# Remainders of x on VectorE alone, ownership masks and gates sooner, and tile 2 turned raw with its mean taken off in PSUM

## The diff under test

Four things change. The remainders of tiles 2 and 3 are made by `x_lower` on VectorE, at the head of iterations 1 and 2, and `x_rest`, `x_lower_act` and the copy `ident_r` go. `own_in_extra` (4 small VectorE instructions) moves from iteration 1 to ahead of the statistics of tile 0; `gates_by_pass` (3 small ones) moves from iteration 2 to ahead of the statistics of tile 1. Tile 2 is turned raw at the same place on TensorE as before and gets its mean taken off by two full 32-bit products, so it is not centred by ScalarE.

```diff
-    LOWER_ON_PE = range(2, 4)
-    CENTRE_IN = {0: (2,), 1: (3,), 2: (4,), 3: (5,), 4: (6, 7)}
-    TURN_IN = CENTRE_IN
+    CENTRE_IN = {1: (3,), 2: (4,), 3: (5,), 4: (6, 7)}
+    TURN_IN = {0: (2,), **CENTRE_IN}
-    REST_AHEAD_IN = (1,)
-    TURNED_RAW = 2
+    TURNED_RAW = 3
...
-            sc.activation(ident_r[:], ident[:], ACT.Copy).then_inc(ident_r_done, 1)
...
-            def x_lower_act(t):
-                sc.wait_ge(x_rest_done, t - LOWER_ON_PE[0] + 1)
-                sc.activation(xT[:, t, 1].rearrange("p c n -> p (c n)"), ps_turned_of(t)[:, 0:D], ACT.Copy,
-                              scale=-1.0).then_inc(xT_lo_done, 1)
...
-            def x_rest(t):
-
-                pe.wait_ge(xT_hi_done, t + 1)
-                pe.matmul(ps_turned_of(t)[:, 0:D], ident_r[:], xT[:, t, 0].rearrange("p c n -> p (c n)"), start=False, stop=True,
-                          skip_group_check=True).then_inc(x_rest_done, 1)
...
-                if i in REST_AHEAD_IN:
-                    for t in TURN_IN[i - 1]:
-                        x_rest(t)
                 if a_pass(i - 1):
                     turn_a(i - 1)
-                if i not in REST_AHEAD_IN:
-                    for t in TURN_IN.get(i - 1, ()):
-                        if t in LOWER_ON_PE:
-                            x_rest(t)
...
                 for t in TURN_IN.get(i, ()):
-                    turn_x(t)
+                    if t < TURNED_RAW:
+                        turn_raw_x(t)
+                        take_mean_off(t)
+                    else:
+                        turn_x(t)
...
+            own_in_extra()
             measure(0)
             aggregate(0)
             add_eps(0)
+            gates_by_pass()
             measure(1)
...
                 for t in TURN_IN.get(i - 1, ()):
-                    if t not in LOWER_ON_PE:
-                        x_lower(t)
+                    x_lower(t)
...
                 if i == 1:
                     add_eps(3)
-                    own_in_extra()
...
-                if i == 2:
-                    gates_by_pass()
```

More of the change, by code:

```diff
@@ L106, in build_block @@
         neg_ident = sb("neg_ident", [P, P], F32R)
-        ident_r = sb("ident_r", [P, P], F32R)
         ones_bf = sb("ones_bf", [P, P], BF16)
@@ L235, in build_block @@
         neg_ident_done = sem("neg_ident_done")
-        ident_r_done = sem("ident_r_done")
         gates_done = sem("gates_done")
@@ L280, in build_block @@
         xT_hi_done = sem("xT_hi_done")
-        x_rest_done = sem("x_rest_done")
         xT_lo_done = sem("xT_lo_done")
@@ L599, in _ @@
                     centre(t)
-                if i in REST_AHEAD_IN:
-                    for t in turned:
-                        x_lower_act(t)
                 if a_pass(i):
@@ L646, in ctx_rest @@
                     pe.wait_ge(neg_ident_done, 1)
-                    pe.wait_ge(ident_r_done, 1)
                 pe.wait_ge(ctx_hi_done, e + 1)
```

## The program it belongs to

```python
h  = layernorm(x)
for e in range(4):                       # the token id picks one of 4 experts
    y_e = (silu(h @ Wc[e].T) * (h @ Wc[e].T)) @ Wc[e].T
x1 = x + tanh(g_xattn) * y_of_its_expert
n  = layernorm(x1)
g  = argmax(n @ router_W.T)              # 8 low-rank experts
out = x1 + tanh(g_ffn) * (n @ W_base.T + b_base + 2.0 * (n @ A[g].T) @ Bw[g].T)
```

## Where the time went without the edit

| | |
|---|---|
| time, median of 3 runs | 60.52 us (60.51 to 60.73) |
| the profiled execution | 60.43 us |
| its span in the profile | 58.7 us |
| PE (TensorE) busy | 49.2 us (84%) |
| DVE (VectorE) busy | 42.0 us (72%) |
| ACT (ScalarE) busy | 37.4 us (64%) |
| POOL (GpSimd) busy | 36.8 us (63%) |
| 13 to 15 us: PE, DVE, ACT busy of 2.00 | 1.83, 1.54, 1.83 |
| 17 to 19 us: PE, DVE, ACT busy of 2.00 | 2.00, 1.93, 1.49 |
| 19 to 21 us: PE, DVE, ACT busy of 2.00 | 1.93, 1.88, 1.81 |

### Profiler output for the unedited kernel

How to read it: one execution, slowest core, us unless ns; L and a number is a source line. 1 busy time by engine, 2 the same in 40 slices (tenths; PEclk the granted TensorE clock), 3 DMA queues, 4 the chain that set the end, 5 groups by cost and what they waited for, 6 DMA issues and landing times.

```text
span 58.7 us, 1273 instructions
## 1 busy us (share of the span) xinstructions
PE 49.2 (84%) x330; PEld 40.7 (69%) x331; DVE 42.0 (72%) x159; ACT 37.4 (64%) x113; POOL 36.8 (63%) x67
## 2 busy tenths in 40 slices
PE   0999999999989999899999999999999999553000
PEld 0144663797779978789998967999999999332000
DVE  3279785287979999876877788649999999953000
ACT  4448589148976969959695555999889886110000
POOL 5914676797881607399553009997678786986600
PEclk9999999999999999999999999999999999999965
DMA  0369722442322158400000000000002230222220
GB/s 0 23 118 322 256 84 70 115 87 92 70 109 70 36 60 208 161 24 6 0 0 11 0 0 6 0 0 0 0 0 89 84 106 6 89 89 89 89 89 0
DMA packets 4952, 3.90 MB, mean 66 GB/s; under 512 B 2889, under 2 KB 4433, under 8 KB 4945
## 3 DMA queue, kind: packets, MB, share of 16 engines
q0 software_dynamic: 768, 2.10, 11.6%
q1 hardware_dynamic: 3888, 1.72, 11.4%
q10 hardware_dynamic: 288, 0.00, 0.2%
HBM read 2.77 MB, written 1.05 MB: 65 GB/s over the span
## 4 chain that ended last, share of the span: by engine, by line
PE 52%; DVE 13%; POOL 12%; issue 8%; DMA 6%; ACT 1%; DVEq 0%
PE ps_ffn L792 7%; PE ps_y L750 7%; DMA xs<-in_x,row_of 6%; PE ps_h L750 6%; PE ps_aT L672 6%; POOL out_x L454 6%; POOL xs L394 5%; PE ps_hmT L750 5%; PE ps_ffn L750 5%; PE ps_ffn L805 2%; DVE in_slot L922 2%; PE ps_xT L792 2%; PE ps_h L792 2%; PE ps_x1T L672 1%; DVE act L1022 1%
## 5 line engine op out<-in xcount | busy, mean ns | idle before, releaser
L394 POOL DMA_INDIRECT xs<-in_x,row_of x8 | 8.0, 997 | 3.1 <-issue 1.9
L454 POOL DMA_INDIRECT out_x<-res,row_of x8 | 8.1, 1012 | 2.9 <-DVE res L1068 1.7
L446 POOL TENSOR_TENSOR res<-xs,bias 128x256 f32<-128x256 f32 x8 | 5.7, 741 | 4.4 <-DVE xs L1041 4.4
L750 PE MATMUL ps_h<-ctx_hi,xT 128*128 (+1 forms) x24 | 5.7, 300 | 0.2 <-issue 0.2
L992 DVE BATCH_NORM_STATS2 stat<-xs 128x6 f32<-128x256 f32 x8 | 3.4, 422 | 2.4 <-DMA xs<-in_x,row_of 2.4
L805 PE MATMUL ps_ffn<-warm 128*128 128x512 bf16 x8 | 3.6, 604 | 1.5 <-DVE warm L896 1.5
L750 PE MATMUL ps_hmT<-ctx_hi,xT 128*128 (+1 forms) x20 | 4.8, 300 | 0.0
L750 PEld LDWEIGHTS ps_h<-ctx_hi,xT 128*128 128x128 f32 x24 | 4.1, 188 | 0.5 <-issue 0.4
L672 PE MATMUL ps_aT<-ident,act 128*128 128x128 f32 x20 | 4.0, 282 | 0.5 <-DVE aT_lo L1016 0.3
L1016 DVE TENSOR_TENSOR aT_lo<-ps_aT,aT_hi 128x256 fp32r<-128x256 f32 x10 | 4.2, 416 | 0.1
L582 ACT ACTIVATE stat_out<-xs,neg_mean 128x256 f32<-128x256 f32 x8 | 4.1, 510 | 0.3
(11 more groups left out here) (223 smaller groups left out, 179.7 us busy)
## 6 DMA issues: line engine op xcount, KB each, us to landing
ctx_nat<-in_ctx SPq DMA_DIRECT2D x4, 256.0 KB, 4.8
ffn_nat<-in_L_ffn_W_base SPq DMA_DIRECT2D x1, 256.0 KB
xs<-in_x,row_of POOLq DMA_INDIRECT x8, 3.2
lora_b_nat<-in_L_ffn_Bw SPq DMA_DIRECT2D x2, 64.0 KB, 2.7
ffn_nat<-in_L_ffn_A SPq DMA_DIRECT2D x1, 128.0 KB
bias_raw<-in_L_ffn_b_base SPq DMA_DIRECT2D x1, 128.0 KB, 3.3
out_x<-res,row_of POOLq DMA_INDIRECT x8
ids<-in_itok_BxS SPq DMA_DIRECT2D x1, 4.0 KB, 1.6
```

The source lines that it names most:

```text
L394: pool.indirect_dma_start(xs[:, t, :], None, x_rows, bass.IndirectOffsetOnAxis(row_of[:, t:t + 1], 0)).then_inc(rows_in[t], 16)
L446: pool.tensor_tensor(res[:, t], xs[:, t], bias[:], ALU.add).then_inc(biased, 1)
L454: pool.indirect_dma_start(out_rows, bass.IndirectOffsetOnAxis(column(row_of, t), 0), res[:, t, :], None).then_inc(rows_out, 16)
L750: last = pe.matmul(ps, v, w, start=(k == 0 and m == 0), stop=(k == KC - 1 and m == 2))
```

## Measured

Faster: a run takes 0.61% less time than it did.

The kernel after took 60.12 us (median of 5 runs, 59.95 to 60.43), the kernel before 60.52 us (median of 5 runs, 60.45 to 60.77). The ratio is 0.9939, with a 95% interval of 0.9910 to 0.9967: 0.40 us or 0.6% faster. The profiled execution is the longest of the five: 60.43 us with a span of 58.7 us, just what the profiled execution before took. Its trace is therefore read twice: for what the change gained up to 19 us, and for how this execution lost it again.

What follows compares the result with a forecast made beforehand. The prediction took VectorE from the landing of tile 3's gather (13.87 us), then TensorE, to bound the kernel. Savings of 0.15 + 0.12 = 0.27 us, most reaching the end, gave 60.27 us, range 59.90 to 60.65 us.

Steps and rivals of the forecast that it cites:

- 0.15 us saved in iteration 1: On VectorE after the gather of tile 3: four mask instructions (0.55 us) out, remainder of tile 2 (0.40 us) in, 0.15 us saved.
- 0.12 us saved on TensorE: On TensorE's chain: the remainder product of tile 3 leaves it, 0.12 us saved.
- taking the gates out of iteration 2: On VectorE in iteration 2: it more than pays for the remainder of tile 3, VectorE not being last there; no gain counted.
- the mean of tile 2 in PSUM costs nothing: On TensorE before pass 1's first product: about 0.69 us added, product 0.3 us later, nothing counted as the chain waits for gating.
- Most of it will reach the end: From the changed stretch to the kernel's end: engines stay full, so most of the 0.27 us saved remains, giving 60.27 us.
- The strongest way to the other side: Later tile 2 and first product of pass 1 hold up passes 1 and 2 by 0.3 us or more: 60.85 us; slower: 0.14.

## Review

### Why the prediction was right, and where it was short

**The outcome.** The change made the kernel 0.40 us faster (60.52 to 60.12 us, ratio 0.9939, interval 0.9910 to 0.9967). The forecast was 60.27 us, that is 0.25 us of a sum of 0.27 us, with 59.90 to 60.65 us as the range. The direction and the main mechanism held. The sum was too small (counted at the turning of pass 2, two traces show 0.45 and 0.35 us where it says 0.27 us), and it lacked one risk, a late gather. These two misses pull in opposite ways, so that the median came as near the forecast as it did is in part luck.

**The main cause.** After the gather of tile 3 has landed (13.9 us), the chain of waits runs through VectorE. Counted from the statistics of tile 3, the change brings the turning of the activation of pass 1 on TensorE 0.23 us sooner (2.82 to 2.59 us) and that of pass 2 0.45 us sooner; a second profiled execution of the same kernel has 0.13 and 0.35 us. In an execution in which the gather of tile 6 is in time (tile 2 centred on ScalarE, all else as after) the turning of pass 3 comes 0.48 us sooner. Neither part does this alone. With only the masks and gates moved, the kernel took 60.55 us beside 60.65 us before (ratio 0.9978) and the turning of pass 1 came at 2.84 us, since VectorE then stood 0.47 us waiting for a silu that ScalarE started behind the remainder copy of tile 2. With only the remainders moved to VectorE it took 60.74 us (ratio 1.0013) and the turning of pass 1 came at 3.01 us, as the remainder of tile 2 put 0.33 us onto VectorE's chain. Together, the small instructions make the place on VectorE that the remainder takes, and the remainder's move makes ScalarE start that silu at 15.02 instead of 15.25 us.

**The step "0.15 us saved in iteration 1".** It was priced as masks of 0.55 us out, a remainder of 0.40 us in. From the gating of pass 0 to the statistics of tile 4, start to start, VectorE needed 0.90 us before and 0.76 us after: 0.14 us, as said. The term was still short, since the gating of pass 1 came another 0.07 us sooner behind it. Before, it had started 0.40 us behind the start of the statistics of tile 4, at 15.75 us, just after the silu on ScalarE had ended at 15.72 us. After, it starts 0.33 us behind them, as with the remainders moved alone, so VectorE by itself could have begun it at about 15.68 us before (15.35 + 0.33). The sum had treated the chain as VectorE alone; ScalarE's copy of the remainder was a second limit at the same place:

```profile
15.25 0.47 ACT L565 ACTIVATE silu<-ps_hmT,rstd 128x256 f32<-128x256 f32 x1
...
15.75 0.48 DVE L1022 SCALAR_TENSOR_TENSOR act<-ps_hmT,rstd,silu 128x256 f32<-128x256 f32 x1
```

In the kernel after the silu ends at 15.48 us (15.02 + 0.46), ahead of the gating at 15.58 us.

**The step "0.12 us saved on TensorE".** Right. The last of the six matmuls of the second product of pass 0 starts 0.84 us behind the turning of pass 1 now (16.52 to 17.36 us) and with the remainders moved alone (17.16 to 18.00 us); before, with the remainder product between, it started 0.96 us behind it (16.71 to 17.67 us). The difference is the 0.12 us of the forecast.

**The step that missed: "taking the gates out of iteration 2", with VectorE "not last there".** The prediction gave that nothing. The time from the turning of pass 1 to that of pass 2 on TensorE shows what it was worth:

| | gates in iteration 2 | masks and gates moved |
|---|---|---|
| remainders of tiles 2 and 3 on TensorE and ScalarE | 2.11 us (before) | 2.06 us |
| remainders on VectorE | 2.04 us | 1.89 us (after) |

Moving the gates gave 0.05 us while the remainder of tile 3 was not on VectorE, and 0.15 us once it was. With the remainders moved and the gates left in place, the remainder of the activation of pass 1 ended on VectorE at 19.05 us (18.64 + 0.41), and TensorE, which waits for it, began the turning of pass 2 at 19.20 us, though its last matmul before had started at 18.93 us and such matmuls follow each other by 0.12 us:

```profile
18.64 0.41 DVE L1016 TENSOR_TENSOR aT_lo<-ps_aT,aT_hi 128x256 fp32r<-128x256 f32 x1
...
18.93 0.28 PE L750 MATMUL ps_hmT<-ctx_hi,xT 128*128 x1
...
19.20 0.41 PE L672 MATMUL ps_aT<-ident,act 128*128 128x128 f32 x2
```

So VectorE was last there by 0.15 us. In the kernel before it was level with TensorE: the same remainder ended at 18.68 us, and the turning began at 18.82 us, where TensorE's own work would have brought it at about 18.81 us (18.69 + 0.12):

```profile
18.26 0.42 DVE L1016 TENSOR_TENSOR aT_lo<-ps_aT,aT_hi 128x256 fp32r<-128x256 f32 x1
...
18.82 0.41 PE L672 MATMUL ps_aT<-ident,act 128*128 128x128 f32 x2
```

After, that remainder ends at 18.21 us (17.80 + 0.41), and TensorE comes to the turning at 18.41 us with its own work just done. Of the 0.22 us between 2.11 and 1.89 us the remainder product is 0.12 us. The other 0.10 us are several short waits; the longest that the trace shows is 0.04 us ahead of the first product of pass 3, which began 0.14 us behind the end of the remainder copy of tile 3 on ScalarE (17.83 to 17.97 us). How the rest divides is not isolated.

**The step "the mean of tile 2 in PSUM costs nothing".** Right in what it costs, too high in its terms. The two products take 0.37 us of TensorE from their first start to the start of the next product (13.55 to 13.92 us), where the prediction put the 0.69 us of a recorded length, and they delay the first product of pass 1 by 0.12 us, not by the 0.3 us estimated, as TensorE had stood idle for the centred tile. And it gains nothing: with tile 2 centred as before the kernel kept the same gain (ratio 0.9945 against 0.9939), and the turnings of passes 1 and 2 came at the same times within 0.01 us. That part of the change is neutral, since TensorE's next work on the chain waits for the gating of pass 0.

**What the prediction lacked: the gather of tile 6.** "Most of it will reach the end" holds where the gather is in time: from the turning of pass 3 to the last store the kernel before took 33.27 us, and with the gathers issued sooner 33.29 and 33.26 us (with tile 2 centred, 33.42 us). The times of the kernel after fall in two groups, 10 executions at 59.95 to 60.27 us and 7 at 60.40 to 60.57 us, and both of its profiled executions are of the upper one. There the gather of tile 6 landed 4.68 and 4.6 us after its issue instead of 2.9 to 3.1 us, VectorE stood 0.54 and 0.56 us ahead of the statistics of tile 6, and in the first of the two VectorE and TensorE ran from 20.8 us on within 0.01 us of the times before (the turning of pass 3 at 21.06 us in both). That the other five of the upper group had the same wait is inferred from their times. The kernel before reached these statistics only at 19.38 us, so a landing at 19.53 us would have cost it about 0.15 us. The faster chain turned a gather that had mattered little into a limit. With the gathers of tiles 5 and 6 issued about 0.7 us sooner (the rstd of tiles 0 and 1 left out) all 12 executions stayed at or below 60.30 us, and the ratio was 0.9898 and 0.9902 instead of 0.9939 and 0.9938. That it was the timing of the gather and not the lighter GpSimd is argued from the turnings of passes 1 and 2, which came no sooner; the two were not run apart.

**Why the gather is late.** In both late executions a 16 KB packet of a queue that the profile calls instruction starts while the gather's packets are under way (at 16.56 us for 1.72 us, and at 16.71 us for 1.66 us), and three packets of the gather wait; the first of them starts within 0.02 us of its end. In the six other profiled executions, of this kernel's variants and the kernel before, that packet comes only behind the gather's last one, at 17.56 us or later. That is two of two against none of six, but no run moved the packet, so this cause is read from traces and not tested, and why it comes at 16.6 us in some executions and at up to 20.1 us in others stays open. The Trainium skill (DMA: Bandwidth & Descriptors, "Anatomy of one DMA — SWDGE (gpsimd) path") says that the fixed part of a transfer is mostly the wait for its confirmation of arrival and not its setup. The traces here don't agree: the gather of tile 0 in the kernel after was issued at 6.34 us, its 48 packets started from 8.20 to 9.05 us, and it landed at 9.36 us, so only 0.3 us of 3.0 us lie behind its last packet; and the extra time of the late gather begins ahead of its last packets.

**The strongest way to the other side** was that the later tile 2 and the later first product of pass 1 would hold up the passes behind them, for 60.85 us. It did not come about: the 0.12 us ended in the wait for the gating of pass 0.

### What to carry to other kernels

Where an engine carries the chain, ask which wait ends second to last at the same place: here masks off VectorE and a remainder moved off TensorE and ScalarE took 0.6% off the time together, while alone the first took off 0.2% and the second nothing that could be measured. Before a saving is carried to the end, look for the next transfer that the sooner work will meet, and compare its landing with the time at which the faster engine will want it; its spread from execution to execution then becomes the kernel's. And where traces of different executions are compared, count stations from the last common event (here the landing of one gather) instead of from the start of the span.

### What the runs showed that I had not expected

The same gather, issued at the same place, landed after 2.9 to 3.1 us in four profiled executions and after 4.6 to 4.7 us in two, the two in which a 16 KB packet of the instruction queue started in its midst. The kernel after has two groups of times, 59.95 to 60.27 us (10 runs) and 60.40 to 60.57 us (7 runs), and both late gathers are of the upper one. Two products of 128 columns in full 32-bit that take a mean off in PSUM cost TensorE 0.37 us from their first start to the start of the next product (13.55 to 13.92 us), though their recorded length with the pipeline's tail is 0.61 us: the start to start difference is what to put into a sum.
